# Attention and quantised FFN on one core: the quantised tile turned by a transposing DMA, two token tiles at once in the tail bank, the bias added by GpSimd

### Which function is being tuned?

```python
# x: (8, 512, 512); 16 query heads and 4 key/value heads of 32
q, k, v = x @ Wq, x @ Wk, x @ Wv                     # split into heads, k and v repeated 4 times
attn = softmax(q @ k.T / sqrt(32)) @ v @ Wo
x = layernorm(x + attn)
w_scale = clip(max|weight|, 1e-8) / 127              # per row of the (512, 512) weight
w_q = clip(round(weight / w_scale), -128, 127)
x_scale = max(max|x| / 127, 1e-12)                   # per token
x_q = clip(round(x / x_scale), -128, 127)
y = (x_q @ w_q.T) * x_scale * w_scale + bias
out = layernorm(x + y)
```

### What does the change do?

For the 28 tiles of the first seven sequences the rounded tile no longer goes through TensorE. ScalarE rounds it into a new buffer (adding ROUND in float32), takes ROUND off again into the same buffer as bf16, and SP issues one transposing DMA from there to xq_sb. The normalised tile is kept in the x_tok slot of its tile instead of one shared buffer; y_sb is free after the first layernorm, and tail_bank is shared by the output projection of one tile and the FFN of an earlier one. The bias is added by GpSimd to the normalised tile after the rounding, so that VectorE's second residual writes z_sb directly. In the last sequence's tail only the bias moves. All plans have new unit numbers; of these MIDDLE is shown where the tail changes.

```diff
 MIDDLE = dict(
-    front_pe={Q3: (0, 1, 2), 0: (6,), 1: (8,), 2: (13,), 3: (17,), K: (19, 20, 22), Q0: (24, 25, 26), V: (30, 31, 32), VT: (34,), Q1: (36, 38), Q2: (43, 44, 45)},
+    front_pe={Q3: (1, 3), 0: (6,), 1: (10,), 2: (13,), 3: (17,), K: (20,), Q0: (24, 25, 26, 27), V: (29,), VT: (33,), Q1: (36, 37, 38), Q2: (44, 46)},
-    max_lo_dve=(11, 27, 43, 60),
+    max_lo_dve=(11, 27, 45, 59),
-    wo_pe=((9, 13), (26, 27, 28), (40, 41), (49, 51)),
-    load_sp=(12, 12, 33, 48),
-    res1_dve=(18, 29, 41, 51),
+    wo_pe=((9, 11, 14), (20, 21, 22), (31, 34), (39, 40, 42)),
+    load_sp=(0, 15, 21, 36),
+    res1_dve=(15, 23, 34, 44),
-    rstd1_pool=(24, 30, 44, 55),
-    norm1_act=(21, 31, 44, 53),
-    maxx_dve=(21, 32, 43, 55),
-    round_act=(22, 33, 45, 55),
-    xq_pe=(23, 35, 46, 57),
-    xq_act=(23, 36, 46, 58),
-    add_bias_dve=(24, 38, 47, 61),
-    ffn_pe=(24, 37, 46, 60),
-    rescale_dve=(24, 37, 46, 60),
-    res2_dve=(24, 37, 47, 61),
+    rstd1_pool=(23, 30, 38, 47),
+    norm1_act=(19, 27, 36, 47),
+    maxx_dve=(19, 27, 38, 48),
+    round_act=(19, 28, 39, 48),
+    unround_act=(19, 29, 40, 48),
+    turn_sp=(15, 26, 41, 46),
+    bias_pool=(23, 39, 46, 53),
+    load_x_sp=(0, 2, 4, 8),
+    ffn_pe=(28, 37, 50, 57),
+    rescale_dve=(27, 37, 49, 57),
+    res2_dve=(31, 37, 49, 59),
...
-        one_set = dict(y=y_sb[:], xn=xn_sb[:], z=z_sb[:], xq=xq_sb[:], bank=tail_bank)
+        xq_tok = round_sb[:, 0:D // 2].bitcast(BF16)
+        tail_sets = [dict(y=y_sb[:], xn=x_tok[:, t, :], z=z_sb[:], xq=xq_sb[:], bank=tail_bank) for t in range(QT)]
...
+            def take_tail_bank():
+                assert not tail_uses["open"]
+                wait(pe, y_done, tail_uses["wo"])
+                wait(pe, z2_done, tail_uses["ffn"])
...
             def ffn(b, t):
                 w = buffers(b, t)
-                pe.wait_ge(xqt_read, b * QT + t + 1)
+                if is_last(b):
+                    pe.wait_ge(xqt_read, t + 1)
+                else:
+                    pe.wait_ge(xq_turned, (b * QT + t + 1) * 16)
+                    take_tail_bank()
+                    tail_uses["ffn"] += 1
...
-                        if tail and u == plan["xq_pe"][t]:
-                            xq_transpose(b - 1, t)
...
+            def unround_x(b, t):
+                n = b * QT + t
+                act.wait_ge(round_done, n + 1)
+                nc.scalar.activation(xq_tok, round_sb[:], ACT.Copy, bias=-ROUND).then_inc(unround_done, 1)
...
             def residual2(b, t):
                 w, n = buffers(b, t), b * QT + t
                 dve.wait_ge(u_done, n + 1)
-                nc.vector.tensor_tensor(w["bank"], w["bank"], w["xn"], ALU.add).then_inc(z2_done, 1)
-
-            def add_bias(b, t):
-                w, n = buffers(b, t), b * QT + t
-                dve.wait_ge(z2_done, n + 1)
-                if n == 0:
-                    dve.wait_ge(bias_in, 16)
+                dve.wait_ge(xb_done, n + 1)
                 if not is_last(b):
                     wait(dve, out_stored, n * 16)
-                nc.vector.tensor_tensor(w["z"], w["bank"], bias[:], ALU.add).then_inc(xb_done, 1)
+                nc.vector.tensor_tensor(w["z"], w["bank"], w["xn"], ALU.add).then_inc(z2_done, 1)
...
+            def add_bias(b, t):          # GpSimd
+                n, xn = b * QT + t, buffers(b, t)["xn"]
+                if n == 0:
+                    pool.wait_ge(bias_in, 16)
+                pool.wait_ge(round_done, n + 1)
+                nc.gpsimd.tensor_tensor(xn, xn, bias[:], ALU.add).then_inc(xb_done, 1)
...
             def load_residual(b, t):
-                wait(sp, xqt_done, b * QT + t)
+                wait(sp, xn_done, b * QT + t)
                 sp.dma_start(y_sb[:], x[b, t * P:(t + 1) * P, :]).then_inc(x_res_in, 16)
...
+            def turn_xq(b, t):
+                n = b * QT + t
+                sp.wait_ge(unround_done, n + 1)
+                wait(sp, ffn_done, n)
+                sp.dma_start_transpose(xq_sb[:], xq_tok).then_inc(xq_turned, 16)
```

More of the change, by code:

```diff
@@ L54 @@
-    max_pe=(11, 26, 42, 58),
-    max_hi_act=(11, 26, 43, 60),
-    max_lo_dve=(11, 27, 43, 60),
-    o_hi_act=(11, 28, 41, 63),
-    o_lo_dve=(11, 29, 42, 63),
-    wo_pe=((9, 13), (26, 27, 28), (40, 41), (49, 51)),
-    load_sp=(12, 12, 33, 48),
-    res1_dve=(18, 29, 41, 51),
-    stats1_dve=(19, 29, 41, 52),
-    rstd1_pool=(24, 30, 44, 55),
-    norm1_act=(21, 31, 44, 53),
-    maxx_dve=(21, 32, 43, 55),
-    round_act=(22, 33, 45, 55),
-    xq_pe=(23, 35, 46, 57),
-    xq_act=(23, 36, 46, 58),
@@ L69 @@
-    add_bias_dve=(24, 38, 47, 61),
-    ffn_pe=(24, 37, 46, 60),
-    rescale_dve=(24, 37, 46, 60),
-    res2_dve=(24, 37, 47, 61),
-    stats2_dve=(25, 38, 47, 62),
-    rstd2_pool=(30, 36, 54, 63),
-    norm2_act=(31, 46, 54, 63))
-FIRST = dict(
[L77 to L83, removed]
-    norm_dve=(7, 25, 44, 61),
[L85 to L89, removed]
@@ L90 @@
-LAST = dict(
[L91 to L120, removed]
+    front_pe={Q3: (1, 3), 0: (6,), 1: (10,), 2: (13,), 3: (17,), K: (20,), Q0: (24, 25, 26, 27), V: (29,), VT: (33,), Q1: (36, 37, 38), Q2: (44, 46)},
@@ new lines @@
+    front_act={Q3: 3, 0: 5, 1: 10, 2: 12, 3: 18, K: 20, Q0: 27, V: 29, VT: 32, Q1: 37, Q2: 47},
+    front_dve={Q3: 5, 0: 6, 1: 11, 2: 14, 3: 18, K: 20, Q0: 27, Q1: 38, Q2: 47},
+    sums_pe=(5, 19, 39, 53),
+    inv_act=(5, 21, 39, 54),
+    correct_dve=(7, 21, 39, 55),
+    scale_dve=(7, 23, 41, 55),
+    norm_dve=(9, 25, 46, 57),
+    max_pe=(10, 25, 43, 59),
+    max_hi_act=(10, 26, 44, 58),
+    max_lo_dve=(11, 27, 45, 59),
+    o_hi_act=(10, 28, 47, 59),
+    o_lo_dve=(12, 29, 49, 63),
+    wo_pe=((9, 11, 14), (20, 21, 22), (31, 34), (39, 40, 42)),
@@ new lines @@
+    load_sp=(0, 15, 21, 36),
+    res1_dve=(15, 23, 34, 44),
+    stats1_dve=(15, 25, 35, 45),
+    rstd1_pool=(23, 30, 38, 47),
[9 more added lines that the diff above has]
+    res2_dve=(31, 37, 49, 59),
+    stats2_dve=(31, 38, 52, 61),
+    rstd2_pool=(37, 39, 54, 63),
@@ new lines @@
+    norm2_act=(35, 42, 57, 63))
+FIRST = dict(
+    front_pe={Q3: (0, 3), 0: (6,), 1: (7,), 2: (12,), 3: (14,), K: (16, 17, 19, 21), Q0: (23, 25), V: (29, 31, 33), VT: (35,), Q1: (36, 39, 40), Q2: (44, 46, 49)},
+    front_act={Q3: 5, 0: 5, 1: 8, 2: 12, 3: 13, K: 21, Q0: 25, V: 33, VT: 35, Q1: 41, Q2: 50},
+    front_dve={Q3: 5, 0: 6, 1: 10, 2: 12, 3: 13, K: 22, Q0: 27, Q1: 42, Q2: 52},
+    sums_pe=(19, 23, 36, 52),
+    inv_act=(14, 23, 37, 53),
+    correct_dve=(4, 23, 37, 53),
+    scale_dve=(9, 25, 40, 55),
+    norm_dve=(7, 25, 44, 61),
+    max_pe=(8, 26, 42, 56),
+    max_hi_act=(10, 26, 42, 57),
+    max_lo_dve=(11, 26, 42, 59),
+    o_hi_act=(11, 31, 48, 62),
+    o_lo_dve=(8, 29, 47, 63),
+    load_x_sp=(0, 0, 2, 5))
@@ new lines @@
+LAST = dict(
+    front_pe={Q3: (1, 2, 3, 4)},
+    front_act={Q3: 13},
+    front_dve={Q3: 13},
+    sums_pe=(6, 20, 38, 55),
+    inv_act=(5, 21, 38, 55),
+    correct_dve=(7, 22, 39, 53),
+    scale_dve=(7, 23, 42, 54),
+    norm_dve=(9, 23, 42, 56),
+    max_pe=(9, 27, 44, 58),
+    max_hi_act=(11, 28, 43, 62),
+    max_lo_dve=(13, 28, 44, 53),
+    o_hi_act=(10, 24, 43, 63),
+    o_lo_dve=(10, 36, 47, 61),
+    wo_pe=((10, 12, 14), (19, 23, 25), (31, 32, 35, 37), (40, 41, 42)),
+    load_sp=(7, 22, 26, 37),
+    res1_dve=(14, 25, 36, 43),
+    stats1_dve=(14, 26, 38, 43),
+    rstd1_pool=(18, 29, 42, 45),
+    norm1_act=(17, 30, 39, 45),
+    maxx_dve=(18, 29, 40, 47),
+    round_act=(20, 31, 41, 50),
+    unround_act=(20, 31, 41, 52),
+    turn_sp=(21, 30, 44, 45),
+    bias_pool=(21, 40, 47, 56),
+    load_x_sp=(32, 33, 46, 57),
+    ffn_pe=(28, 40, 52, 61),
+    rescale_dve=(28, 39, 49, 58),
+    res2_dve=(29, 39, 50, 58),
+    stats2_dve=(29, 40, 52, 63),
+    rstd2_pool=(33, 45, 53, 60),
+    norm2_act=(33, 45, 57, 63))
@@ L136 @@
 LAST_WO_PE = (45, 57, 59)
-LAST_STEPS = dict(res1=0, rstd1=0, norm1=4, maxx=6, round=7, xqt=8, xq=9, ffn=10, rescale=12, res2=14,
+LAST_STEPS = dict(res1=0, rstd1=0, norm1=4, maxx=6, round=7, bias=7, xqt=8, xq=9, ffn=10, rescale=12, res2=14,
                   rstd2=15, norm2=15)
@@ L204, in attention_ffn_kernel @@
         o_bank, z_bank, front_bank, tail_bank = (bank(n)[:, 0, :] for n in ("o_bank", "z_bank", "front_bank", "tail_bank"))
-        y_sb, xn_sb, z_sb = (sb(n, [P, D]) for n in ("y_sb", "xn_sb", "z_sb"))
+        y_sb, round_sb, z_sb = (sb(n, [P, D]) for n in ("y_sb", "round_sb", "z_sb"))
+        xq_tok = round_sb[:, 0:D // 2].bitcast(BF16)
         xq_sb = sb("xq_sb", [P, KC, P], BF16)
-        one_set = dict(y=y_sb[:], xn=xn_sb[:], z=z_sb[:], xq=xq_sb[:], bank=tail_bank)
+        tail_sets = [dict(y=y_sb[:], xn=x_tok[:, t, :], z=z_sb[:], xq=xq_sb[:], bank=tail_bank) for t in range(QT)]
         last_sets = [dict(y=x_tok[:, t, :], xn=probs[:, 0, t, :], z=probs[:, 1, t, :],
@@ L223, in attention_ffn_kernel @@
         wq_raw, wkv_raw, wo_raw = probs[:, 0], probs[:, 1], prob_sum[:]
-        w_turn = (y_sb[:], xn_sb[:])
```

(81 more changed lines are left out.)

### Where does the old version spend its time?

One profiled execution on the slowest core, in us unless ns is written; L12 is line 12 of the kernel. 1 busy time (PEld: TensorE's weight loads), 2 busy tenths in 40 slices (PEclk: granted clock), 3 DMA queues, 4 the chain that ended last, 5 costly groups with the idle time before them and its releaser, 6 DMA issues.

```text
span 834.7 us, 12189 instructions
## 1 busy us (share of the span) xinstructions
PE 746.7 (89%) x3723; PEld 439.1 (53%) x3752; DVE 641.3 (77%) x1135; ACT 479.8 (57%) x872; POOL 550.0 (66%) x668
## 2 busy tenths in 40 slices
PE   6789988998999989999899989999899989988874
PEld 5455554565455654566455654566455654544431
DVE  4687776787978788788877888787877889786457
ACT  3155565565656656566666556665666656565634
POOL 3318765777777577757767686857767776968622
PEclk9889999999999999999999999999999999998995
DMA  7441213132231322223231322323231421300001
GB/s 199 118 129 45 68 43 107 31 98 71 62 109 47 86 68 88 64 73 80 77 103 34 95 64 66 101 59 92 73 97 27 115 66 52 114 27 26 28 13 51
DMA packets 41200, 61.89 MB, mean 74 GB/s; under 512 B 10432, under 2 KB 12480, under 8 KB 41136
## 3 DMA queue, kind: packets, MB, share of 16 engines
q1 hardware_dynamic: 40064, 58.43, 25.1%
q0 software_dynamic: 1072, 2.69, 1.3%
HBM read 20.71 MB, written 8.39 MB: 35 GB/s over the span
## 4 chain that ended last, share of the span: by engine, by line
issue 34%; POOL 28%; PE 18%; ACT 6%; POOLq 6%; DVE 4%; SPq 1%; DMA 1%; DVEq 0%; ACTq 0%
POOL prob_sum L986 26%; POOLq L995 4%; PE st_bank L373 4%; ACT probs L609 3%; PE s_bank L364 3%; PE o_bank L391 3%; DVE row_max L770 2%; PE front_bank L319 2%; POOLq L993 2%; PE tail_bank L319 1%; PE z_bank L405 1%; POOL rs L996 1%; POOL rs L992 1%; PE st_bank L319 1%; PE front_bank L326 1%
## 5 line engine op out<-in xcount | busy, mean ns | idle before, releaser
L770 DVE TENSOR_REDUCE row_max<-s_bank 128x1 f32<-128x512 f32 x512 | 338.9, 681 | 86.7 <-PE s_bank L364 85.2
L609 ACT ACTIVATE probs<-st_bank 128x512 f32<-128x512 f32 x512 | 292.0, 596 | 167.1 <-PE st_bank L373 157.3
L986 POOL TENSOR_TENSOR prob_sum<-prob_sum,probs 128x512 f32<-128x512 f32 x248 | 309.9, 1282 | 4.9 <-ACT probs L609 4.8
L373 PE MATMUL st_bank<-q_stack,k_stack 98*128 98x512 f32 x512 | 226.3, 444 | 13.2 <-ACT probs L609 7.4
L364 PE MATMUL s_bank<-k_stack,q_stack 96*128 96x512 f32 x512 | 213.7, 420 | 22.0 <-DVE row_max L770 20.8
L986 POOL TENSOR_TENSOR prob_sum<-probs 128x512 f32<-128x512 f32 x128 | 160.5, 1283 | 79.1 <-PE z_bank L405 59.6
L373 PEld LDWEIGHTS st_bank<-q_stack,k_stack 98*128 98x128 f32 x512 | 97.3, 190 | 102.2 <-ACT probs L609 42.2
L364 PEld LDWEIGHTS s_bank<-k_stack,q_stack 96*128 96x128 f32 x512 | 98.5, 192 | 67.5 <-DVE row_max L770 41.5
L391 PE MATMUL o_bank<-probs,v_tok 128*32 128x512 f32 x1024 | 124.6, 605 | 0.0
L991 POOL TENSOR_TENSOR rs<-mv,small 128x1 f32<-128x1 f32 x64 | 12.1, 189 | 146.1 <-DVE mv L816 146.1
L391 PEld LDWEIGHTS o_bank<-probs,v_tok 128*32 128x32 f32 x1024 | 27.0, 110 | 60.3 <-issue 54.1
(11 more groups left out here) (190 smaller groups left out, 983.3 us busy)
## 6 DMA issues: line engine op xcount, KB each, us to landing
q_stack<-q_parts SPq DMA_DIRECT2D x357, 64.0 KB, 2.0
x_tok<-in_L_attn_x SPq DMA_DIRECT2D x36, 256.0 KB, 3.8
y_sb<-in_L_attn_x SPq DMA_DIRECT2D x28, 256.0 KB, 2.7
out<-z_sb SPq DMA_DIRECT2D x28, 256.0 KB, 2.1
k_stack<-k_parts SPq DMA_DIRECT2D x90, 64.0 KB, 2.0
probs<-in_L_attn_Wq SPq DMA_DIRECT2D x1, 1024.0 KB, 10.1
prob_sum<-in_L_attn_Wo POOLq DMA_DIRECT2D x4, 256.0 KB, 8.1
q_stack<-neg_max SPq DMA_DIRECT2D x64, 8.0 KB, 1.8
```

The lines of the kernel that those rows point to most:

```text
L373: nc.tensor.matmul(st_bank[:, j % 2, :], k_stack[0:STACK_M, p, j, kt * P:(kt + 1) * P], q_stack[0:STACK_M, i, j, :], start=True, stop=True ...
L609: nc.scalar.activation(probs[:, kt, j, :], st_bank[:, j % 2, :], ACT.Exp, scale=SCALE).then_inc(exp_done, 1)
L770: nc.vector.tensor_reduce(row_max[:, i % 2, j * QT + qt:j * QT + qt + 1], s_bank[:, qt % 2, :], AX_X, ALU.max).then_inc(max_done, 1)
L986: nc.gpsimd.tensor_tensor(prob_sum[:, j, :], first, probs[:, kt, j, :], ALU.add).then_inc(sum_done, 1)
```

### How fast was the old version?

| | before |
|---|---|
| time, median of 3 runs | 838.55 us (836.49 to 839.56) |
| span of the profiled execution | 834.7 us |
| TensorE matmul busy | 746.7 us, 89% |
| VectorE busy | 641.3 us, 77% |
| GpSimd busy | 550.0 us, 66% |
| ScalarE busy | 479.8 us, 57% |
| chain that ended last, largest shares | issue 34%, GpSimd 28%, TensorE 18% |

### What did the forecast say?

TensorE, busy 94 of 100 us in the overlapped segments, was taken to set the pace. From 838.5 us, less 25 for transposes and their wait, less 2 for the bias, plus 10 given back: 821 us, range 801 to 846.

### What happened to the run time?

The edit saved 2.8% of the run time.

The changed kernel takes 815.89 us (median of 4 runs, 813.42 to 816.59) against 839.05 us for the kernel before on the same chip: a ratio of 0.9721, with a 95% interval of 0.9694 to 0.9748, or 23.2 us less. The profiled execution has a span of 813.5 us, where it was 834.7 us.

The account below looks back on a forecast made before the run.

Parts of the forecast that it names:

- 25 us for the transposes and the wait behind them: TensorE in the tail: fp16 transposes (5.2 us) and wait before FFN matmuls (6.4 us per 13 tiles) both go, 25 us for 28 tiles.
- 10 us given back: ScalarE waits for the scale, GpSimd meets one more wait, SP's stream is held by each transposing DMA: about 10 us lost.
- the way to a slower kernel: SP standing at unit 26 delays unit 32's row maxima, 4.5 us in each of seven segments: 31 us, 852 us; slower 0.21.
- 2 us for the bias: VectorE loses the bias, 0.69 us a tile, shortening TensorE's waits for row maxima: 2 us gained over the kernel.
- GpSimd took the bias easily: GpSimd's added 1.28 us a tile mostly fits into its 54.6 of 300 us waiting for VectorE's statistics.

### Why was the prediction right in its time and wrong in its reason?

The forecast was 821 us with a range of 801 to 846, and the kernel takes 815.9. That the sum came out near is luck: the transposes, which were to bring 25 us, brought nothing in the kernel as changed, and the bias, which was to bring 2 us, was worth several times as much.

**What the gain is.** The main cause is the bias on GpSimd together with tiles that overlap in the tail bank under new plans; the turned tile adds nothing as SP's queue was ordered. Three runs show it. With the transposes put back on TensorE and all else as changed, the kernel takes 814.7 us, the same as the changed one. With the bias put back on VectorE it takes 828.5. With both put back, so that only overlap and plans are left, it takes 833.7, a ratio of 0.994 to the kernel before. The bias alone, moved in the kernel before, gives 833.7 us, again 0.994. By these medians each alone brings some half a per cent and the two together 2.9%, so that they can't be priced one by one. The medians hold a part of the clock: with only overlap and plans left, two of the runs took 826 us, at a mean granted clock of 0.964, and the others 831 to 838 us at 0.948 to 0.958. How much is the overlap and how much the new unit numbers was not tried apart. In the last segment the overlap and the last plan do most: it took 84.8 us before, 84.7 with the bias alone moved, 80.3 with only overlap and plans, and 77.1 as changed.

**The step that failed: 25 us for the transposes and the wait behind them.** The prediction took 0.9 us a tile, 0.4 of transposes and 0.5 of waiting for the evacuation, and gave all of it to the DMA. The rows were read rightly, for the wait ahead of the FFN matmuls did go from 7.0 us to 0.0 in 300 us. But it goes without the DMA too: with overlapping tiles and the transposes on TensorE it is 0.7 us. A wait that a rearrangement removes was booked to the operation that was replaced in the same change. With the transposing DMA put alone into the kernel before, the time rose to 892.8 us. And the 0.4 us of transposes bought nothing in the kernel as changed, since SP gave the time back.

**A mis-sized term: 10 us given back.** The prediction named the place: SP stands at unit 26 for ScalarE's second pass of unit 29, and the row maxima that unit 32 needs are issued behind it. It put 31 us on this as the way to a slower kernel and 10 us for all the giving back. The trace has it in each middle segment, with TensorE's next weight load held up for 1.06 us in one that was looked at, and issuing the transposing DMA two units later brings 11.3 us (804.6 us). So with the transposing DMA in that later place it is about 10 us ahead of transposes on TensorE (814.7 less 804.6), though the units of those were set once and not searched; in the kernel as changed, SP's order cost just as much. The Trainium skill, "VectorE: DVE Perf Modes", Rules for kernel authors, advises TensorE for a 128x128 transpose where a result in PSUM will do, and the crossbar DMA otherwise. Here the two ways measured the same at first (814.7 and 815.9 us), and with SP's order mended the measurement goes against the advice.

**The other mis-sized term: 2 us for the bias.** The prediction looked at VectorE's busy share, 81%, and counted only a part of the 6.9 us that TensorE waits for row maxima. Putting the bias back costs 12.7 us, for 28 instructions of 0.69 us in the overlapped segments, or 19 us of VectorE's time. Part of that is the clock, for in the six middle segments TensorE then spends 41.0 us at 0.50 instead of 23.9. But the wait costs time by itself: with the transposes on TensorE and the same 20.5 us at 0.50 in both profiled executions, the bias on VectorE makes the middle segments 9.9 us longer and TensorE's wait for row maxima 7.9 us longer (20.5 us instead of 12.6). VectorE's instructions stand between row maxima, and each score matmul needs one of two banks back. GpSimd took the bias easily, as forecast: its wait for the statistics fell from 54.6 to 30.9 us in 300 us.

**What was not foreseen: the clock.** Before, the granted clock was 1.00 in nearly all of the middle segments. In the changed kernel it falls to 0.50, that is from 2.4 to 1.2 GHz, once in each of them, in the case looked at after two idle gaps of TensorE of 0.62 and 0.53 us. The 16 matmuls with V then take 3.62 us instead of 1.92, so 1.7 us are lost there, nearly what each middle segment gained (2.1). Over the six segments the time at 0.50 rose from 3.4 to 23.9 us, which is some 10 us by an estimate (half of the difference). Six idle-time matmuls at the end of each middle segment left two falls of six and brought 5.0 us, although they are 8.3 us of work; they also closed an idle gap, so that the 5.0 us need not be the clock's alone.

### What carries over to other kernels?

A wait ahead of an operation belongs to the order of the work as much as to the operation: put the old operation back under the new order before crediting the new one. A DMA that waits for a late result should not stand in an in-order queue ahead of one that an engine needs sooner; here, moving it by two units brought 11.3 us. And an engine that is busy 80% of the time in a tight two-buffer loop with the pacing engine may have far less than 20% to spare: here 19 us more of its work cost 12.7 us.

### What did the runs show of the hardware?

- A transposing DMA of a 128x512 bf16 tile (128 KB) within SBUF lands 2.4 us after its issue, and plain ones by SP land after 2.0 us (64 KB within SBUF) and 2.0 to 3.3 us (256 KB of x or of the results, from or to DRAM). "Advanced Engine Details and Errata" of the Trainium skill says under its X-Bar Transpose (TRN2) that such DMAs are as fast as regular ones. The trace agrees for the time to landing; in SP's stream the transposing one takes 1.2 us, where the plain ones of this kernel have medians of 0.3 to 0.6 us.
- TensorE can gain by being given useless work: 8.3 us of matmuls whose result is overwritten made the kernel 5.0 us faster, with the granted clock at 1.00 where it had fallen to 0.50.
